# Second and third small attention: a second score product with keys on partitions instead of transposes

## The edit

For layers 2 and 3 `small_attention` is replaced by `key_masked_attention`. It works on groups G of four heads and all 256 queries of a batch. The scores are still computed with queries on partitions, but only for their maximum; the negative maxima are turned by one small matmul, split in two parts and written by DMA as two more rows of the query stack, against rows of ones in the key stack. A second score product with keys on partitions then gives shifted, masked scores, whose exponential is already the operand of the value product. Stacks hold two heads in each half of the partitions (rows 0 to 50 and 64 to 114). The value products are 256 queries wide, and those of two key tiles stand together in one of every four slots s. All projections and their stores come ahead of the first scores; the loops over batches are unrolled.

```diff
+class Masked:
+    def __init__(self, name, keys, scale):
+        self.name, self.SK, self.scale = name, keys, scale
+        self.KT = keys // P
+        self.U = self.KT // 2
+        self.NS = 4 * self.U
+        self.SX = keys - S
...
+        order = [("x", 0), ("x", 1)]
+        for b in range(B):
+            order += [("q", b)] + [("k", b, kk, seg) for kk in range(KD) for seg in segs]
+            order += [("v", b, c) for c in range(self.KT // 2)] + ([("x", b + 2)] if b + 2 < B else [])
...
+M2 = Masked("l2", 512, 0.25)
+M3 = Masked("l3", 768, 1.0 / 16)
+ROWS_S, ROWS_T = 49, 51
+NG = 4 * B
+def key_masked_attention(nc, sh, L, k_src, weights, cols_dram, rows_dram, mask_dram, gate_dram, dest):
...
+        q_stack = [sb(f"q_stack{i}", [P, 2, Q], FP32R) for i in range(4)]
+        k_stack = [sb(f"k_stack{i}", [P, 2, SK], FP32R) for i in range(4)]
+        values = sb("values", [P, B, KT, NH, 32])
+        pt = [sb(f"pt{i}", [P, 4, 2, Q]) for i in range(2)]
...
+        s_pair = lambda n: sh.bank[n % 2][:]
...
+        t_bank = lambda use: sh.one(4 + ring_index[use] % 3)
+        back_bank = lambda G: t_bank(("back", G))[:, 0:2 * P]
...
+        head_order = (0, 2, 1, 3)
+        pair_of = lambda h: (h // 2 * 64, h % 2)
+        av_slots = {4 * u + 6: u for u in range(U)}
...
+            def load_stacks(G):
+                b, kk, h8 = G // 4, G // 2 % 2, G % 2 * 4
+                if G % 4 == 0:
+                    sp.wait_ge(q_stored, (b + 1) * 48)
+                if G % 2 == 0:
+                    sp.wait_ge(k_stored[kk], (b + 1) * 48 * len(L.segs))
+                if G >= 4:
+                    sp.wait_ge(st_done, (G - 3) * NS)
+                for half in range(2):
+                    at = h8 + 2 * half
+                    sp.dma_start(k_stack[G % 4][half * 64:half * 64 + ROWS_S, :, :].bitcast(FP32),
+                                 k_rows[b, kk].rearrange("(r h) k -> r h k", h=H8)[:, at:at + 2, :]).then_inc(stack_loaded[G % 4], 16)
+                    sp.dma_start(q_stack[G % 4][half * 64:half * 64 + 3 * HD, :, :].bitcast(FP32),
+                                 q_rows[b, kk].rearrange("(r h) q -> r h q", h=H8)[:, at:at + 2, :]).then_inc(stack_loaded[G % 4], 16)
+            def load_shift(G):
+                sp.wait_ge(shift_ready, G + 1)
+                for half in range(2):
+                    for n in range(2):
+                        row = half * 64 + ROWS_S + n
+                        sp.dma_start(q_stack[G % 4][row:row + 1, :, :].bitcast(FP32),
+                                     shift[n][half * 4:half * 4 + 4, :].bitcast(FP32)).then_inc(shift_loaded, 16)
...
+            for b in range(B):
+                sp.wait_ge(chunk_used, L.n_chunk["q", b] + 1)
+                for r in range(3):
+                    sp.dma_start(q_rows[b, :, r * P:(r + 1) * P, :].rearrange("k p q -> p k q"),
+                                 q_part[r // 2][:].bitcast(FP32)).then_inc(q_stored, 16)
+                for kk in range(KD):
+                    for seg in L.segs:
+                        _, at, n = seg
+                        sp.wait_ge(chunk_used, L.n_chunk["k", b, kk, seg] + 1)
+                        for r in range(3):
+                            sp.dma_start(k_rows[b, kk, r * P:(r + 1) * P, at:at + n],
+                                         k_part[r % 2][:, kk, at:at + n].bitcast(FP32)).then_inc(k_stored[kk], 16)
+                if b == 0:
+                    for G in range(3):
+                        load_stacks(G)
+            for G in range(NG):
+                load_shift(G)
+                if G + 3 < NG:
+                    load_stacks(G + 3)
...
+            def scores(G, i):
+                pair, qt = i // 2, i % 2
+                n = G * 4 + i
+                if i == 0:
+                    pe.wait_ge(stack_loaded[G % 4], (G // 4 + 1) * 64)
+                if L.parts == 1:
+                    if n >= 2:
+                        pe.wait_ge(max_done, n - 1)
+                    for half in range(2):
+                        at = slice(half * 64, half * 64 + ROWS_S)
+                        pe.matmul(s_pair(n)[:, half, :], q_stack[G % 4][at, pair, qt * P:(qt + 1) * P],
+                                  k_stack[G % 4][at, pair, :], start=True, stop=True).then_inc(scores_done, 1)
+                else:
+                    for half in range(2):
+                        at = slice(half * 64, half * 64 + ROWS_S)
+                        if n >= 1:
+                            pe.wait_ge(max_done, 2 * n + half - 1)
+                        for c in range(2):
+                            last = pe.matmul(sh.bank[half][:, c, 0:PW], q_stack[G % 4][at, pair, qt * P:(qt + 1) * P],
+                                             k_stack[G % 4][at, pair, c * PW:(c + 1) * PW], start=True, stop=True)
+                        last.then_inc(scores_done, 1)
+            def shift_rows(G):
+                pe.wait_ge(max_done, (G + 1) * NSC)
+                bank_free(pe, ("shift", G))
+                pe.matmul(shift_bank(G), neg_max[:, G % 2, :], sh.ident[:], start=True, stop=True).then_inc(shift_turned, 1)
+            def scores_turned(G, s):
+                u, h = s // 4, head_order[s % 4]
+                base, pair = pair_of(h)
+                if s == 0:
+                    pe.wait_ge(shift_loaded, (G + 1) * 64)
+                bank_free(pe, ("st", G, s))
+                rows_of = slice(base, base + ROWS_T)
+                for k in range(2):
+                    at = slice((2 * u + k) * P, (2 * u + k + 1) * P)
+                    last = pe.matmul(t_bank(("st", G, s))[:, k * Q:(k + 1) * Q], k_stack[G % 4][rows_of, pair, at],
+                                     q_stack[G % 4][rows_of, pair, :], start=True, stop=True)
+                last.then_inc(st_done, 1)
+            def av(G, i):
+                pe.wait_ge(exp_done, G * NS + (i // 2 + 1) * 4)
+                if i == 0 and G > 0:
+                    pe.wait_ge(av_copied, G)
+                for h in range(4):
+                    last = pe.matmul(av_bank[h * 32:(h + 1) * 32, :], values[:, G // 4, i, G % 4 * 4 + h, :],
+                                     pt[unit(G, i // 2) % 3][:, h, i % 2, :], start=i == 0, stop=i == KT - 1)
+                last.then_inc(av_done, 1)
...
+            for n in range(N_CHUNKS):
+                chunk(n)
+            pe.wait_ge(chunk_used, N_CHUNKS)
+            pe.wait_ge(values_blank, 2 * B)
+            pair_slots = {0: 0, 2: 1, 4: 2, 6: 3} if L.parts == 1 else {0: 0, 3: 1, 6: 2, 9: 3}
+            for G in range(NG + 4):
+                for s in range(NS):
+                    if 0 <= G - 2 < NG:
+                        scores_turned(G - 2, s)
+                    if G < NG and s in pair_slots:
+                        scores(G, pair_slots[s])
+                    for late in range(2):
+                        if s + late * NS in av_slots and 0 <= G - 2 - late < NG:
+                            for k in range(2):
+                                av(G - 2 - late, 2 * av_slots[s + late * NS] + k)
+                    if s == 2 and 0 <= G - 1 < NG:
+                        shift_rows(G - 1)
+                    if s == 5 and 0 <= G - 3 < NG:
+                        back(G - 3)
+                    if s == NS - 1 and 0 <= G - 3 < NG and (G - 3) % 4 == 3:
+                        turn((G - 3) // 4)
+                    if s == 3 and 0 <= G - 4 < NG and (G - 4) % 4 == 3:
+                        outward((G - 4) // 4)
...
+            def exp(G, s):
+                u, h = s // 4, head_order[s % 4]
+                act.wait_ge(st_done, G * NS + s + 1)
+                n = unit(G, u)
+                if n >= 3:
+                    act.wait_ge(av_done, (n - 2) * 2)
...
+                act.activation(pt[n % 3][:, h, :, :], t_bank(("st", G, s)).rearrange("p (s q) -> p s q", s=2), ACT.Exp)\
+                   .then_inc(exp_done, 1)
...
+            def maxima(G, i):
+                pair, qt = i // 2, i % 2
+                n = G * 4 + i
+                if G >= 2 and i == 0:
+                    dve.wait_ge(shift_turned, G - 1)
+                to = neg_max[:, G % 2, :].rearrange("p (h t) -> p h t", h=2)[:, :, pair * 2 + qt]
+                if L.parts == 1:
+                    dve.wait_ge(scores_done, 2 * n + 2)
+                    dve.tensor_reduce(to, s_pair(n), AX.X, ALU.max, negate=True).then_inc(max_done, 1)
+                else:
+                    for half in range(2):
+                        dve.wait_ge(scores_done, 2 * n + half + 1)
+                        dve.tensor_reduce(to[:, half:half + 1], sh.bank[half][:, :, 0:PW], AX.XY, ALU.max, negate=True)\
+                           .then_inc(max_done, 1)
...
+def head_minor(m):
+    return m.reshape(*m.shape[:-1], KD, H8, HD).swapaxes(-1, -2).reshape(m.shape)
...
-             l2_w=side(l2("Wq").T, l2("Wk").T, l2("Wv").T, l2("Wo").T), l2_cols=small_columns(zero, zero),
```

(22 more changed lines are left out.)

325 lines of the change are left out of this document (added).

## What the kernel has to compute

```python
def _L2_xattn_ref(hidden_states, audio_kv, audio_attention_mask, Wq, Wk, Wv, Wo, ln_gamma, ln_beta, gate):
    ...
    a = _layer_norm(audio_kv, ln_gamma, ln_beta)
    Q = (hidden_states @ Wq.T).reshape(B, Tt, HEADS, HEAD_DIM).transpose(0, 2, 1, 3)
    K = (a @ Wk.T).reshape(B, Ta, HEADS, HEAD_DIM).transpose(0, 2, 1, 3)
    V = (a @ Wv.T).reshape(B, Ta, HEADS, HEAD_DIM).transpose(0, 2, 1, 3)
    scores = jnp.einsum('bhtd,bhsd->bhts', Q, K) * scale
    ...
    scores = jnp.where(mask, scores, jnp.float32(-jnp.inf))
    attn = jax.nn.softmax(scores, axis=-1)
    out = jnp.einsum('bhts,bhsd->bhtd', attn, V)
    ...
    return hidden_states + jnp.tanh(gate) * out

def _L3_xattn_ref(x, latents, attention_mask, ...):
    ...
    h = jnp.concatenate([x, latents], axis=1)
    ...
    attn = jnp.einsum('bkhd,bnhd->bhkn', q, kmat) / DH
    ...
    attn = jax.nn.softmax(attn.astype(jnp.float32), axis=-1).astype(q.dtype)
    attn_out = jnp.einsum('bhkn,bnhd->bkhd', attn, v).reshape(b, k_len, H)
    attn_out = attn_out @ out_w + out_b + residual
    out = rmsnorm(attn_out, postnorm_w)
    out = jax.nn.gelu(out @ mlp_w1 + mlp_b1) @ mlp_w2 + mlp_b2
    return out + residual
```

## Baseline

| what | value |
|---|---|
| time, median of 3 runs | 2225.08 us (2222.45 to 2226.16) |
| span of the profiled execution | 2221.8 us |
| busy in it: PE / PEld / DVE / ACT / POOL | 88% / 76% / 71% / 58% / 25% |
| busy from 1570 to 2230 us: PE / DVE / ACT | 501.2 / 471.2 / 371.0 us |
| attention of layer 2, by windows of 10 us | about 1630 to 1830 us |
| attention of layer 3, by windows of 10 us | about 1830 to 2150 us |
| median from issue to landing of a load of 277 KB | 2.7 us |

### One profiled run, no edit

The page is one execution under the profiler, slowest core; times in us unless marked ns, Lnnn a source line. Parts: engine busy times, 40 slices in busy tenths (PEclk is TensorE's granted clock), DMA queues, the critical chain, the costliest instruction groups (busy, mean ns, idle before and its releaser), DMA issues. The chain is left out here.

```text
span 2221.8 us, 52851 instructions
## 1 busy us (share of the span) xinstructions
PE 1953.6 (88%) x16584; PEld 1682.1 (76%) x16584; DVE 1581.0 (71%) x4169; ACT 1289.0 (58%) x2688; POOL 548.1 (25%) x979
## 2 busy tenths in 40 slices
PE   4999999999689999999979699999449985888868
PEld 3888898988578989888867577777337774777757
DVE  5766766767566767766765598798748884787765
ACT  2655555655255555655543488688337773766652
POOL 2444444444134444444431000000120002000001
PEclk7999999999799999999989799999769997999999
DMA  5000000000000000000010311110145415434320
GB/s 190 24 18 19 19 14 19 19 5 20 17 6 21 15 19 19 9 16 19 20 41 1 107 32 55 56 33 17 43 124 125 125 34 148 86 94 88 72 56 19
DMA packets 60090, 103.87 MB, mean 47 GB/s; under 512 B 8770, under 2 KB 32776, under 8 KB 59156
## 3 DMA queue, kind: packets, MB, share of 16 engines
q1 hardware_dynamic: 58916, 101.04, 16.4%
q10 hardware_dynamic: 1008, 0.70, 0.1%
HBM read 66.82 MB, written 18.87 MB: 39 GB/s over the span
## 5 line engine op out<-in xcount | busy, mean ns | idle before, releaser
L356 POOL TENSOR_TENSOR probs<-probs,denom 128x512 f32<-128x512 f32 x256 | 266.4, 1040 | 503.9 <-DVE denom L694 501.6
L683 DVE CUSTOM_DVE_ANT_0 junk<-bank,zeros,lk_pair 128x512 f32<-128x512 f32 x256 | 189.8, 746 | 43.6 <-PE bank L41 40.6
L1187 ACT ACTIVATE l1probs<-l1probs,l1neg_max 128x512 f32<-128x512 f32 x256 | 183.7, 722 | 50.5 <-DVE l1neg_max L1289 48.8
L571 ACT ACTIVATE probs<-bank,neg_max 128x512 f32<-128x512 f32 x256 | 176.0, 687 | 61.1 <-DVE neg_max L683 61.0
L1289 DVE CUSTOM_DVE_ANT_0 l1probs<-bank,l1mask 128x512 f32<-128x512 f32 x256 | 175.0, 686 | 33.4 <-PE bank L1083 27.4
L700 DVE TENSOR_TENSOR pt_lo<-bank,pt_hi 128x512 fp32r<-128x512 f32 x256 | 172.4, 674 | 6.5 <-ACT pt_hi L584 6.5
L584 ACT ACTIVATE pt_hi<-bank 128x512 fp32r<-128x512 f32 x256 | 152.4, 595 | 35.9 <-PE bank L466 35.9
L1094 PE MATMUL bank<-ident,l1probs 128*128 128x128 f32 x1024 | 161.1, 280 | 9.2 <-ACT l1probs L1187 6.1
L1289 DVE CUSTOM_DVE_ANT_1 l3probs<-bank,l3zeros 128x768 f32<-128x768 f32 x128 | 122.2, 955 | 60.0 <-PE bank L1083 57.5
L39 PE MATMUL bank<-pt_hi,v_hi 128*128 128x256 f32 x512 | 153.9, 300 | 7.9 <-DVE xs L670 5.7
L1094 PEld LDWEIGHTS bank<-ident,l1probs 128*128 128x128 f32 x1024 | 122.1, 143 | 41.5 <-issue 15.7
(11 more groups left out here) (378 smaller groups left out, 6045.3 us busy)
## 6 DMA issues: line engine op xcount, KB each, us to landing
raw<-in_packs_dram SPq DMA_DIRECT2D x17, 768.0 KB, 4.1
l3k_stack<-l_k_rows SPq DMA_DIRECT2D x48, 192.0 KB
l2k_stack<-l_k_rows SPq DMA_DIRECT2D x48, 128.0 KB
raw<-in_packs_dram SPq DMA_DIRECT2D x17, 277.0 KB, 2.7
wq_all<-in_wq_dram SPq DMA_DIRECT2D x2, 2048.0 KB, 8.0
l1q_stack<-l_q_rows SPq DMA_DIRECT2D x96, 32.0 KB
l2q_stack<-l_q_rows SPq DMA_DIRECT2D x48, 64.0 KB
l3q_stack<-l_q_rows SPq DMA_DIRECT2D x48, 64.0 KB
```

What stands on the lines that cost most here:

```text
L356: pool.tensor_tensor(probs[:, g % NPB, :], probs[:, g % NPB, :], denom[:, g % NPB:g % NPB + 1].broadcast_to([P, S]), ALU.mult)\
L571: act.activation(probs[:, g % NPB, :], s_bank(g), ACT.Exp, bias=neg_max[:, at], scale=SC0, accum_out=total[:, at]).then_inc(exp_ready, 1)
L683: dve.tensor_tensor_reduce(out=junk[:, g % 2, :], in0=s_bank(g), in1=zeros[:].broadcast_to([P, S]), scale=-SC0, scalar=lk_pair[:, b * QT + ...
L1187: act.activation(to, to, ACT.Exp, bias=at, scale=-1.0).then_inc(exp_ready, 1)
```

## Measured

New time over old: 1.0131, so slower.

The changed kernel takes 2254.8 us (2241.1 to 2262.7, 4 runs) against 2225.6 us: the ratio is 1.0131, 95% interval 1.0094 to 1.0168. It is slower, by 1.3%. The profiled execution, 2258.3 us, has a span of 2256.1 us, of which TensorE is busy 88% as before; VectorE falls from 71% to 65%, ScalarE from 58% to 52%. Less is done, and it takes longer.

The account below looks back on a forecast made before the run. It took both stages to be bounded by TensorE, VectorE and ScalarE taking turns, TensorE nearest. Start-up, stores, loops, fill and drain replaced 520 us by 486 (2190) or, overlapped, 431 (2136); it chose 2158 us, range 2112 to 2205.

Parts of the forecast that it names:

- the sum of the loops: Attention loops of layers 2 and 3: 106 and 153 us with overlap, 128 and 186 without, plus fill and drain 12 and 18.
- products on the two halves of the rows run side by side: Score products in both attention loops: if the row halves overlap, scores halve and the other engines' floors bind.
- forecast floors of 6.5 and 9.5: Per group in layers 2 and 3: us held by engines other than TensorE, from exponentials at 0.72 us and maxima.
- The price of a product of 256 columns: Added turned score products, 16 per group in layer 2, 24 in layer 3: 10 / 70 = 0.143 us each.
- The sum without overlap: Both stages, row halves not side by side: 486 against 520 us, giving a kernel time of 2190 us.
- The projections put ahead: Before each attention loop: stores of 9.4 and 12.6 MB take 48 and 64 us at 197 GB/s, start-up 10 and 20.
- no bank is late: Both attention loops: never stated; group times were summed from engine work, with no term for waiting on PSUM banks.
- The named way to slower: Attention loops: nothing overlaps and the shift rows' 2.7 us DMA trip precedes all 32 groups; about 2265 us, slower 0.10.

## Review

### Why the prediction was wrong

The main cause of the measured slowdown is TensorE's granted clock. The new loops make TensorE wait some 2 us at a time for VectorE to free a bank of PSUM, the memory to which TensorE writes its products: in 11 of the 16 groups of layer 3, once more at each batch end of layer 3, and twice at each batch end of layer 2 (a batch end is where the attention of a finished batch is turned and goes through the output projection). During or just behind these waits the clock falls to half, and the loops ran at a mean of 0.66 and 0.64 of full speed, where the loops before ran at 0.98 and 0.99. With nothing changed but the order of three steps on VectorE (the low parts of the shift and of the turned attention, and in layer 2 the output product), so that it empties those banks before it takes the maxima of the slot, the clock is back at 0.98 and 1.00 over 15 groups of each layer (0.69 and 0.65 over the same groups without the change) and the kernel takes 2159.4 us instead of 2254.8, 0.9712 of the time before (0.9687 to 0.9736).

The step that failed is the sum of the loops. The prediction took a group at the engines' work alone and at full clock, 106 + 12 us for layer 2 and 153 + 18 us for layer 3 with the row halves side by side, 128 + 12 and 186 + 18 us without, and it had no term for late banks or for a lower clock. The loops took 186 and 264 us. Point by point:

- That products on the two halves of the rows run side by side: right. A group takes 7.0 us in layer 2 and 10.0 in layer 3 where the clock is full and the long waits are gone, against forecast floors of 6.5 and 9.5. (Of these floors the exponentials, 8 and 12 of 0.72 us, make 5.8 and 8.6; the prediction does not say what the rest is.)
- VectorE and ScalarE: right in size. The maxima took 1.222 and 0.952 us, forecast 1.22 and 0.95; the exponential 0.60 us, forecast 0.72.
- The price of a product of 256 columns, 0.143 us: read wrong, with little weight. It was a stretch of 10 us before over its 70 matmuls, of which the last 19 had 512 columns; those of 256 start 0.117 us apart there. The sum without overlap was some 17 us too long by it, an estimate from these two numbers.
- The projections put ahead: forecast 10 + 48 and 20 + 64 us with start-up; the stretches took 41 and 66 us, at a mean of 255 and 244 GB/s; the 197 GB/s of the forecast was too low a rate.
- That no bank is late, which the sum took for granted: wrong. Three banks serve five uses, and VectorE, which works in order, freed those of three uses behind maxima that take 1.2 to 1.8 us. The waits that the records of TensorE show for this sum to 40 us (19.7 + 7.7 + 6.6 + 6.0).
- The clock: not in the forecast at all, and the larger part. The order put right takes 107 us off the profiled execution (2256.1 to 2148.7), and the waits explain at most those 40. In a group of layer 3, 3.4 us went (13.5 to 10.1) while the wait shrank by 1.2 (1.86 to 0.63). In layer 2 a group without batch end takes 7.0 us at 1.00 and 10.3 at 0.50. The split rests on these differences; no run took the waits away and kept the clock low.
- The named way to slower, about 2265 us, came near the measured time by another mechanism: it had the halves not overlap and the shift rows' trip through DMA in front of each group. The halves do overlap, and in the loops that trip costs TensorE 0.6 us at most in a group. So the match is luck.
- The forecast itself, 2158 us, is next to the 2159.4 us that the kernel takes with VectorE's order changed, and that is in part luck too: there the loops took 143 and 192 us (1674 to 1817 and 1888 to 2080 us), more than the forecast had with the halves side by side, and the projections with start-up 41 and 71, less than it had.

The rival, that the new products on 49 and 51 rows hold the clock down whatever TensorE waits for, is refuted for both loops: with the banks freed first they ran at 0.98 and 1.00 with all these products in. Before that, with the output projections of three batches left out, and with them the waits, layer 2 had run its whole loop at 1.00; and with VectorE's shift alone made earlier, layer 3 rose from 0.65 to 0.85 while layer 2, untouched in that run, stayed at 0.69. What remains open is why, once the clock is low, it can stay so without such waits: for tens of microseconds with TensorE recorded as busy 9.89 of 10 us, and at 0.56 and 0.54 through both loops when a product on 128 rows was added ahead of each pair of turned score products, where the longest waits were 1.5 us.

The Trainium skill, page "TensorE: Matmul & The Clock Gate", section "A second HAM failure mode: psum-queue depth-cycling", tells of a kernel in which TensorE idles briefly between groups of matmuls while it cycles through PSUM banks, so that its clock swings between the two levels. These runs agree: three banks in turn, waits of 1.9 to 2.6 us, means of 0.69 and 0.65 over 15 groups of each layer, and 0.98 and 1.00 with waits of 1.0 us at most.

### What to carry to other kernels

When a change makes the engines' work shorter, follow each shared bank from the product that fills it to the step that frees it, in the order in which that engine runs, and put the short step that frees a bank ahead of the long one that does not. In the profile read the granted clock of the stretch before the busy time: here TensorE was 88% busy before and after. A wait of 2 us is dearer than 2 us where it brings the clock down with it: 1.2 us less of waiting took 3.4 us off a group of layer 3.

### What the runs showed of the hardware

The clock fell during or just behind waits of 1.9 to 2.6 us. It held at 0.98 and 1.00 in loops whose waits were 1.0 us at most, but for one short fall behind waits of 0.51 and 0.73 us (a mean of 0.83 over those 10 us). Once down it stayed at 0.50 in stretches without long waits, with TensorE recorded as busy 9.89 of 10 us.

A matmul on all 128 rows among products on half the rows is dear. At half clock, 0.51 us passed between its start and that of the next product. The Trainium skill, page "TensorEngine Tiling (Array Packing)", section "Tiling Modes", states that a change of the tiling mode drains TensorE; the 0.51 us, where 256 columns on half the rows take about 0.2, agree. That the drain is the reason is not shown by itself. Adding 320 such products to the slow kernel cost about 210 us, with the clock lower as well (0.56 and 0.54 against 0.69 and 0.65), while as many added products of the same columns on 51 rows, into the same banks, made no difference that can be told (1.0166 against 1.0131).
